# The transfer of the softmax denominators, issued by ScalarE instead of SyncE

## The edit

SyncE no longer issues the transfer of the denominators. ScalarE issues it, in its own stream behind the copy of `av3` and ahead of the negation of the maxima. The waits are the same: for the inversion of the pair before, and for the four copies.

```diff
 @block.sync
-            def denominators(p):
-                hold(sp, den_inverted, p)
-                for i in range(4):
-                    until_drained(sp, f"av{i}", p)
-                sp.dma_start(den[:, :], ut[C - 1:128:C, p % 2, :, :, :]).then_inc(den_loaded[p % 2], 16)
...
             for turn in range(TURNS):
                 stage(turn, 0, load_columns)
-                stage(turn, 3, denominators)
                 stage(turn, 2, maxima)
...
 @block.scalar
+            def denominators(p):
+                hold(act, den_inverted, p)
+                for i in range(4):
+                    until_drained(act, f"av{i}", p)
+                act.dma_start(den[:, :], ut[C - 1:128:C, p % 2, :, :, :]).then_inc(den_loaded[p % 2], 16)
...
                 stage(turn, 3, attn_sums, 2)
                 stage(turn, 3, attn_sums, 3)
+                stage(turn, 3, denominators)
                 stage(turn, 2, maxima)
```

## What the kernel has to compute

```python
def _L0_attn_ref(v, WQ, WK, WV, Wout, bout):
    q = (v @ WQ).reshape(B, S, H, C)
    k = (v @ WK).reshape(B, S, H, C)
    val = (v @ WV).reshape(B, S, H, C)
    scores = jnp.einsum('bshc,bthc->bsth', q, k) * SCALE
    A = jax.nn.softmax(scores, axis=2)
    u = jnp.einsum('bsth,bthc->bshc', A, val).reshape(B, S, H * C)
    return u @ Wout + bout
...
h = _L0_tok_ref(x, L0_tok_W_qry, L0_tok_W_key, L0_tok_v, L0_tok_b)
h = h + _L0_attn_ref(_layernorm(h, axis=-1), ...)
h = h + _L0_ffn_ref(_layernorm(h, axis=-1), ...)
```

## The kernel as it stood

| what | before |
|---|---|
| time, median of 3 runs | 1440.7 us (1440.38 to 1441.63) |
| the profiled execution, its span | 1440.41 us, 1438.5 us |
| granted clock of TensorE | 0.997 |
| busy: TensorE / VectorE / ScalarE / GpSimd | 96% / 75% / 57% / 29% |
| chain that ended last: TensorE / VectorE / ScalarE / DMA | 93% / 3% / 2% / 0% |
| DMA queues of the pipeline and of the start (q1 / q10) | 40,102 / 864 packets |
| SyncE's issue of the columns `xt`, in the turn shown below | 1.72 us |
| waits of TensorE for the transfer of the maxima, whole run | 0.3 us, once |
| waits of VectorE for the transfer of the denominators, whole run | none listed |

### Its profile

One profiled execution on the slowest core, in us unless ns is written; L12 is line 12 of the kernel. 1 busy time (PEld: TensorE's weight loads), 2 busy tenths in 40 slices (PEclk: granted clock), 3 DMA queues, 4 the chain that ended last, 5 costly groups with the idle time before them and its releaser, 6 DMA issues.

```text
span 1438.5 us, 26381 instructions
## 1 busy us (share of the span) xinstructions
PE 1386.6 (96%) x10410; PEld 686.1 (48%) x10410; DVE 1076.3 (75%) x2453; ACT 821.2 (57%) x1061; POOL 424.1 (29%) x804
## 2 busy tenths in 40 slices
PE   5789999999999999999999999999999999999996
PEld 3434544455544445554454555444455544444432
DVE  2568777778877777887777788777778877777644
ACT  1145566555656655565665565665556666655653
POOL 2232123333222333322233332233333223331113
PEclk9999999999999999999999999999999999999998
DMA  3000000000000000000000000000000000000000
GB/s 84 8 10 9 9 2 13 13 13 13 13 13 1 13 13 13 13 13 12 2 13 13 13 13 14 7 7 13 13 13 13 13 6 8 13 9 6 6 8 8
DMA packets 41090, 17.51 MB, mean 12 GB/s; under 512 B 35204, under 2 KB 40452, under 8 KB 40902
## 3 DMA queue, kind: packets, MB, share of 16 engines
q1 hardware_dynamic: 40102, 14.74, 4.1%
q10 hardware_dynamic: 864, 1.07, 0.3%
HBM read 10.72 MB, written 4.06 MB: 10 GB/s over the span
## 4 chain that ended last, share of the span: by engine, by line
PE 93%; DVE 3%; ACT 2%; DMA 0%; issue 0%; POOL 0%; SPq 0%; POOLq 0%; DVEq 0%; ACTq 0%
PE psum L791 16%; PE psum L835 15%; PE psum L780 15%; PE psum L846 15%; PE psum L762 9%; PE psum L813 4%; PE psum L868 4%; PE psum L801 4%; PE psum L879 3%; PE psum L944 2%; PE psum L822 2%; PE psum L927 1%; PE psum L858 1%; PE psum L928 1%; DVE mx L559 1%; PE psum L905 1%
## 5 line engine op out<-in xcount | busy, mean ns | idle before, releaser
L296 POOL TENSOR_TENSOR yw<-yw 124x512 f32<-124x512 f32 (+2 forms) x192 | 160.6, 837 | 899.8 <-DVE yw L550 889.8
L559 DVE TENSOR_REDUCE mx<-psum 128x4 f32<-128x992 f32 x256 | 294.8, 1183 | 49.0 <-PE psum L813 48.8
L341 ACT ACTIVATE prob<-psum 124x992 f32<-124x992 f32 x256 | 248.2, 996 | 122.4 <-PE psum L791 122.3
L791 PE MATMUL psum<-g,nst 64*124 64x496 f32 x1024 | 256.1, 599 | 1.3 <-ACT prob L341 1.0
L329 ACT ACTIVATE hid<-psum 128x992 f32<-128x992 f32 x256 | 251.6, 1000 | 8.7 <-PE psum L780 6.8
L780 PE MATMUL psum<-n2st,w 64*128 64x496 f32 x1024 | 241.0, 581 | 1.5 <-DVE utn L541 0.8
L835 PE MATMUL psum<-hid,w 128*64 128x496 f32 x1024 | 232.5, 585 | 0.3 <-ACT hid L329 0.3
L846 PE MATMUL psum<-prob,nn 124*64 124x496 f32 x1024 | 232.4, 585 | 0.0
L335 ACT ACTIVATE yt<-psum,b 128x496 f32<-128x496 f32 x128 | 84.4, 694 | 185.5 <-PE psum L835 185.5
L347 ACT ACTIVATE ut<-psum 128x496 f32<-128x496 f32 x128 | 74.9, 585 | 182.3 <-PE psum L846 182.3
L310 POOL TENSOR_TENSOR tanh<-kq 128x28 f32<-128x28 f32 (+8 forms) x288 | 142.6, 495 | 105.7 <-DVE kq L686 105.7
(11 more groups left out here) (115 smaller groups left out, 1662.5 us busy)
## 6 DMA issues: line engine op xcount, KB each, us to landing
xt<-in_xT SPq DMA_DIRECT2D x32, 128.0 KB, 3.4
xin<-in_x SPq DMA_DIRECT2D x32, 128.0 KB, 2.2
out<-res SPq DMA_DIRECT2D x32, 124.0 KB
const<-in_const SPq DMA_DIRECT2D x1, 524.0 KB, 4.3
hid<-in_W1T ACTq DMA_DIRECT2D x1, 512.0 KB, 6.5
w<-in_W2T SPq DMA_DIRECT2D x1, 512.0 KB
g<-mneg SPq DMA_DIRECT2D x32, 15.5 KB
den<-ut SPq DMA_DIRECT2D x32, 15.5 KB
```

The source lines that it names most:

```text
L296: link(nc.gpsimd.tensor_tensor(q[:, :, 0:width, :], q[:, :, 0:width, :], q[:, :, width:2 * width, :], ALU.add))
L341: nc.scalar.activation(prob[0:HALF, i % 4, :].rearrange("p (k n) -> p k n", k=2), banks_of(f"s{i}")[0:HALF, :, 0:PAIR], ACT.Exp).then_inc( ...
L559: V.tensor_reduce(mx[:, st, :, 2 * four:2 * four + 2, b], banks_of(f"mx{i}")[:, :, 0:PAIR].rearrange("p r (k s) -> p r k s", k=2), AX.X, A ...
L791: last = mm(banks_of(f"s{i}")[0:HALF, par, 0:PAIR], nst[rows, p % 2, keys], g[rows, p % 2, 2 * four:2 * four + 2, b * TOKENS:(b + 1) * TOK ...
```

## Forecast, written ahead of the run

The prediction took the kernel as bound by TensorE (93% of the chain that ended last). With zero gain and no added cost reaching TensorE, it forecast 1440.8 us, 8 times in 10 between 1439.0 and 1443.0.

## Timing with the edit

About level: a run takes 0.17% more time than it did.

The kernel after takes 1443.08 us (median of 20 runs, 1440.74 to 1444.73) against 1440.54 us (20 runs, 1437.38 to 1442.46). The ratio is 1.0017, with a 95% interval of 1.0011 to 1.0024: slower by about 2.5 us. The interval does not reach down to 1, so the loss is real; the bound of 0.2% lies inside it.

The account below looks back on a forecast made before the run.

Parts of the forecast that it names:

- the bound of 0.2%: Limit between the forecast's outcomes: faster by over 0.2% chance 0.05, within 0.2% 0.85, slower by over 0.2% 0.10.
- No gain from an earlier transfer: Denominators' transfer: they had landed before VectorE's reciprocal, so issuing up to 0.08 us earlier stays unused; gain zero.
- hand-over: From ScalarE's last copy, ending at 719.98, to SyncE's issue at 720.06: at most 0.08 us, removed by the change.
- No cost in a turn of the steady state: ScalarE before the negated maxima: an added issue of 0.54 us fits into 0.71 us of idle time, so nothing moves.
- the extra waits: Waits added to ScalarE's stream, already met: may push the maxima by some 0.1 to 0.3 us, an estimate.
- Nothing reaches TensorE: Sum at TensorE's scores: a 0.3 us shift of the maxima disappears in the gap before the scores at 725.30.
- The way to the slower side: ScalarE held 1.72 us in the issue, scores wait some 0.3 us in each of 32 turns: about 1450 us.

## Review

### Why the prediction was right for 31 turns and missed the loss of one

**Main cause of the measured outcome.** The kernel after took 1443.08 us beside 1440.54. In one turn of 32, the first in which denominators are transferred, ScalarE's issue stands ahead of the negation of the maxima and delays it, and TensorE's scores wait 2.18 us for the maxima's transfer in place of 0.26. Of these 1.92 us 1.02 are the later issue of the maxima's transfer, and 0.90 a longer time from its issue to the scores. They are lost once, in the filling of the pipeline, and are not made up, because TensorE is busy almost without a gap afterwards (1276.6 of the next 1280 us). The measured ratio, 1.0017 with an interval of 1.0011 to 1.0024, is 1.6 to 3.5 us of 1440.5, and the 1.92 us lie within that. With only that one transfer issued by ScalarE (the other 31 by SyncE) the kernel took 1442.97 us beside 1439.61 of before (ratio 1.0018, 1.0007 to 1.0029); with only that one put back on SyncE it took 1439.65 (1.0004, 0.9995 to 1.0014); with all 32 on ScalarE, but behind the maxima, 1439.20 (1.0004, 0.9995 to 1.0013). So it is the order in ScalarE's stream in that turn, and not the engine that issues.

**No gain from an earlier transfer: right.** The prediction held that at most 0.08 us of hand-over could be saved, and that VectorE's reciprocal runs in its own order and doesn't wait for the denominators. In after the hand-over is no shorter than before (ScalarE issues 0.12 us after the end of its copy, 720.82 against 720.70; SyncE did so after 0.08), and the reciprocal again follows the copy of keys and queries with no idle time. The Trainium skill, "DMA: Bandwidth & Descriptors", section "Issuing engines are not separate DMA queues", says that starting transfers on several engines at once only saves the sequencer's time to initiate them. This trace agrees: 0.52 us of issue stand in ScalarE's stream for 0.54 in SyncE's, and no transfer is used earlier.

**No cost in a turn of the steady state: right.** The prediction put the issue of 0.54 us into the 0.71 us for which ScalarE stands idle before the maxima. It took 0.52 us, the maxima were still released by TensorE, and from 105 to 1385 us TensorE was busy 1276.65 us beside 1276.56. The further 0.1 to 0.3 us that the prediction allowed for the extra waits, without a row for them, did not show: in the steady turn that it took its rows from, the maxima started 1.31 us after the start of the last copy, and 1.29 before. In the turn right behind the first one they do start some 0.9 us late (134.22 us beside 132.63, of which 0.7 is the distance between the two runs), and TensorE does not wait for them.

**"Nothing reaches TensorE", for all turns: wrong.** That step took one turn from the middle of the run for every turn. In the first turn with denominators three of its numbers are other ones:
- There is no idle time of ScalarE to hide in. No pair has come to the experts' output yet, so the eight transposes of it (1.09 us from 719.28 us in the steady turn of before) do not stand ahead of the maxima; TensorE transposes the maxima sooner (done at 99.87 us in before, ahead of the end of ScalarE's last copy at 100.17), and before the change the maxima started 0.48 us after that copy had started. With the issue between them it was 1.92 us.
- The issue is longer: 1.13 us the first time, in place of 0.54. What that length alone is worth no run shows, for none has a first issue of the usual length in that turn.
- There is no gap that takes up a shift. The scores started 4.2 us after the issue of the maxima's transfer in the steady turn (721.08 to 725.30 us in before), but 2.07 us after it in this one, with a wait of 0.26 us already. The profile of before lists that wait as 0.3 us, once in the whole run; it marked the turn in which every delay of the maxima shows in full.

**The way to the slower side: right in its path, wrong in its size.** The prediction's strongest way was an issue that holds ScalarE for 1.72 us and scores that wait some 0.3 us in each of 32 turns, 1450 us. The path (issue, maxima, their transfer, scores) is the one that was found, with 1.13 us, in one turn, and 1.92 us for it. The predicted 1440.8 us is 2.3 us below the 1443.08 measured, and the range ended at 1443.0, just short of it. That the ratio came out within 0.2%, which had a chance of 0.85, was in part luck: the prediction put the cost at nothing, and the loss stayed that small because it is taken in one turn only, which it did not foresee; the interval reaches to 1.0024.

**Not the clock.** The two traces also differ at the end, where the granted clock of TensorE between 1385 and 1400 us is 0.77 in after and 1.00 in before: in after part of that stretch ran at 1.2 in place of 2.4 GHz. Just before it, TensorE had stood idle for the same time in both (2.55 and 2.54 us), waiting for the inverses of the last pair. It costs after some 2.4 us in its profiled run. The rows of before, of after, and of the kernel that has only the first transfer back on SyncE:

```profile
1390.98 1.04 PE L944 MATMUL psum<-rden,pick 128*128 128x248 bf16 x8 [2.54 <-DVE rden L533]
...
1392.87 3.03 PE L780 MATMUL psum<-n2st,w 64*128 64x496 f32 x12 [0.84 <-DVE utn L541]
```

```profile
1391.73 1.24 PE L944 MATMUL psum<-rden,pick 128*128 128x248 bf16 x8 [2.55 <-DVE rden L533]
...
1393.61 5.33 PE L780 MATMUL psum<-n2st,w 64*128 64x496 f32 x12 [0.64 <-DVE utn L541]
```

```profile
1391.90 4.46 PE L789 MATMUL psum<-n2st,w 64*128 64x496 f32 x12 [0.84 <-DVE utn L550]
```

The twelve matmuls took 3.03 us in the trace of before, 5.33 in after, and 4.46 in the last of these three kernels, whose median is that of before (1439.65 beside 1439.61 us). So the fall does not go with the loss: a kernel as fast as before has it. From 36 to 72 us, ahead of anything that the change does, the granted clock of after is the lower one as well (0.86 beside 1.00). The mean clock of a run lies between 0.984 and 0.996 in 20 runs of after (median 0.990) and between 0.985 and 0.997 in 27 of before (median 0.989), and the two runs of before with 0.997 took 1442.54 and 1443.10 us, among its longest; so a lower clock is not what makes after slower. The difference of the two profiled spans, 3.2 us, is therefore not a measure of the change: it is the lead of 1.1 us with which after came to the first turn with denominators, turned round by the 1.92 us, and the 2.4 us at the end. The 1.92 us in the one turn are the change's.

### What to carry to other kernels

Before an issue is put into another engine's stream, look at what stands behind it there, in the turns that fill the pipeline as well as in one from the middle: here the stages that make slack were missing in them. A wait that the profile lists only once, however short, is worth looking up: here the one of 0.3 us was in the turn with no slack. Where a transfer has room (here that of the denominators) and the instruction behind it has none (the maxima), the one without room goes first; with that order the same transfers on ScalarE measured no loss clear of noise (ratio 1.0004, 0.9995 to 1.0013).

### What the runs showed of the hardware that was not expected

ScalarE's first issue inside the loop takes about 1.13 us and most later ones 0.52, whichever pair the first one is for: at 99.14 us in after, at 131.60 with the first pair's transfer left to SyncE. The transfers of after (engine and line, number, duration in ns as minimum, median and maximum, first and last start):

```profile
L348 ACTq DMA_DIRECT2D den<-ut x32: 515/516/1127, 99.1 to 1386.2; - x32
```

SyncE's issues of the same transfer took 0.53 to 0.57 us in before, without a long first one. What the first one waits for on ScalarE no run here shows.

The maxima's transfer also took longer to reach the scores in the two slower kernels: 2.97 us (100.76 to 103.73) in after and 3.09 us with only the first transfer on ScalarE, against 2.07 in before. Of the 1.92 us lost 0.90 are this (2.97 − 2.07); the other 1.02 are the later issue of the maxima's transfer, which started 2.31 us after the start of ScalarE's last copy in place of 1.29. (The maxima themselves are 1.44 us later; in before SyncE's own issue of the denominators, up to 100.84 us, held the maxima's transfer back until 100.88, and that is gone in after.) ScalarE's long issue alone does not lengthen the transfer: with the first pair's transfer left to SyncE, it stood ahead of the maxima in the next turn, and the transfer took 2.04 us. In both slower kernels two packets of instructions were moved between the issue and the scores, and none in the other three; the queue of instructions in after from 100.7 to 103.75 us (packets, MB, share of 16 engines):

```profile
q14 instruction: 2, 0.02, 1.6%
```

That the late transfer ran into them is only argued from this, and was not tried; what makes up the 0.90 us stays open.
